# Attention heads on the two row halves of TensorE, block batches, keys as differences, and a rearranged convolution tail

## The diff under test

Queries and keys of a pair of heads lie on the two row halves (head a on partitions 64a to 64a+63), so matmuls have 64 rows, and TensorE's order alternates between the two heads. A score tile takes three matmuls (rounded by rounded, remaining by rounded, rounded by remaining), and a fourth with the maxima in the first two key tiles of a block; from the third on, the tile adds the product with the difference of keys to what stands in the same bank two tiles before. The products with V follow after all 8 steps and go to a score bank. The sums are kept by VectorE and GpSimd each in a tile of its own, and merged. The copies of queries and keys to the other half are gone. The first weights are loaded in parts. Six experts have tiles of their own; the first image's mix is made by VectorE alone; the 3x3 convolution takes six taps straight from hpad. The second image's pooled mean comes from sums of the attention's output, ahead of the projection. All orders are new tables, not shown in full.

```diff
-BATCH = 4
-TAPS = 5
+S_BANKS, R_BANKS = 4, 4
+TAPS = 6
+BATCH = KT
+WHOLE = 2
+SCORE_PARTS = [(kt, part) for kt in range(KT) for part in range(4 if kt < WHOLE else 3)]
+LANES = ("SSSSF" * 2 + "SSSF" * 6, "FF" + "SSSSF" * 2 + "SSSF" * 4 + "SSS" * 2)
+DVE_TILES = ((5, 7), (0, 3, 6, 7), (4, 7), (0, 1, 7), (0, 3), (3, 4, 6, 7), (3, 6, 7), (0, 1, 2, 3, 5))
+MERGE = ("pool", "pool", "pool", "dve", "pool", "dve", "dve", "none")
...
-        Q1 = sb("Q1", [P, HEADS, N], F32R)
...
+        q_hi = sb("q_hi", [P, PAIRS, N], F32R)
+        q_lo = sb("q_lo", [P, PAIRS, N], F32R)
+        k_hi = sb("k_hi", [P, PAIRS, N], F32R)
+        k_lo = sb("k_lo", [P, PAIRS, N], F32R)
+        kd_hi = sb("kd_hi", [P, PAIRS, N - WHOLE * P], F32R)
+        ex_early = sb("ex_early", [P, E - PAIRS, MIX])
...
+        def s_bank(g, kt, a):
+            return S[:, 2 * ((g + kt) % 2) + a, :]
+        def pv_bank(g):
+            return S[:, 2 * (g % 2), :]
+        def merge(eng, ops, g):
...
+            ops.tensor_tensor(psum_p[:, g % 2, :, :], psum_p[:, g % 2, :, :], psum_d[:, :, :], ALU.add).then_inc(block_summed, 1)
...
+            sp.wait_ge(x_loaded[0][2], 16)
+            for at in (0, C):
+                sp.dma_start(w_stage[:, :, at:at + P], wqkv[:, :, at:at + P]).then_inc(w_first_loaded, 16)
...
-            def copy_h(i):
...
+            def tap(i, k):
...
+                dy, dx = k % 3, k // 3 * 2
+                for hf in range(NH):
...
+                    last = nc.tensor.matmul(bank[own(hf), :], mixed[:, i, M1 + k * WID:M1 + k * WID + WID], src, start=(k == 0), stop=(k == TAPS - 1))
...
+            def fill(g, k, a, nh, q):
...
+                nc.tensor.matmul(place(("fill", 0, number)), q_hi[own(a), p, q0:q0 + P], k_hi[own(a), p, px(nh)],
+                                 start=True, stop=True).then_inc(max_filled, 1)
...
-                    nc.tensor.matmul(s_bank(s, a), K1[:, h, kt * P:kt * P + P], Q1[:, h, px(hf)], start=True, stop=False)
...
-                    nc.tensor.matmul(s_bank(s, a), K2[:, h, kt * P:kt * P + P], Q2[:, h, px(hf)], start=False,
-                                     stop=True).then_inc(s_done, 1)
+            def score(i, s, a, part):
...
+                before = 2 * (STEPS * i + s) + a - (2 if kt == 0 else 6 if kt == 1 else 4)
+                whole = kt < WHOLE
+                if part == 0:
+                    wait(pe, exp_done, before + 1)
+                    if kt == 1 and a == 0:
+                        wait(pe, o_saved, g)
...
+                high = k_hi[own(a), p, keys] if whole else kd_hi[own(a), p, keys.start - WHOLE * P:keys.stop - WHOLE * P]
+                if part == 0:
+                    last = nc.tensor.matmul(s_bank(g, kt, a), high, q_hi[own(a), p, px(hf)], start=whole, stop=False, skip_group_check=True)
+                elif part == 1:
+                    last = nc.tensor.matmul(s_bank(g, kt, a), k_lo[own(a), p, keys], q_hi[own(a), p, px(hf)], start=False, stop=False, skip_group_check=True)
+                elif part == 2:
+                    last = nc.tensor.matmul(s_bank(g, kt, a), high, q_lo[own(a), p, px(hf)], start=False, stop=not whole, skip_group_check=True)
+                else:
...
+                    last = nc.tensor.matmul(s_bank(g, kt, a), m_ones[own(a), :], m_row[own(a), b % 2, :], start=False, stop=True, skip_group_check=True)
...
+                    for slot in range(len(LANES[0]) if t < TURNS else 0):
+                        for a in range(2):
+                            if LANES[a][slot] == "F":
+                                if fills:
+                                    fill(*fills[filled_here])
+                                    filled_here += 1
+                            else:
+                                kt, part = SCORE_PARTS[in_lane[a]]
+                                score(i, BATCH * t + kt, a, part)
+                                in_lane[a] += 1
+                    for user in sides(i, t):
...
+                            for s in range(BATCH * t, BATCH * t + BATCH):
...
+                                pv(i, s)
...
+                nc.vector.tensor_tensor(kd[:, at.start - hf * HALF:at.stop - hf * HALF], k_plain[i][:, at],
+                                        k_plain[i][:, at.start - WHOLE * P:at.stop - WHOLE * P], ALU.subtract).then_inc(kd_set, 1)
...
+                    nc.vector.reduce_sum(pool_o[:, :], bank[:, 0:3 * CC].rearrange("p (c k) -> p c k", k=3), AX.X).then_inc(read["osum"], 1)
...
+                    nc.vector.tensor_tensor(pool2[:, :], pool_o[:, :], pool_base[:, :], ALU.add).then_inc(pooled, 1)
...
+            def mix(e):
...
+                    nc.vector.scalar_tensor_tensor(out=mixed[:, 0, :], in0=ex[e], scalar=rw[:, e:e + 1], in1=mixed[:, 0, :],
+                                                   op0=ALU.mult, op1=ALU.add).then_inc(mix_chain, 1)
```

More of the change, by code:

```diff
@@ L112 @@
[L112 to L128, removed]
-WORK = (
[L133 to L140, removed]
@@ new lines, with order_of_fills @@
+WHOLE = 2
+SCORE_PARTS = [(kt, part) for kt in range(KT) for part in range(4 if kt < WHOLE else 3)]
+LANES = ("SSSSF" * 2 + "SSSF" * 6, "FF" + "SSSSF" * 2 + "SSSF" * 4 + "SSS" * 2)
+FILLS = 2 * NH * QT
+def order_of_fills():
+    return [a for slot in range(len(LANES[0])) for a in range(2) if LANES[a][slot] == "F"]
+FILL_LANES = order_of_fills()
+EVEN_LANES = [0, 1] * (FILLS // 2)
+LAST_Z_AT = 6
+PAD_BY_POOL = ((), (0,))
+SIDE = (
[5 rows of a table added]
+     4: [("tap", 0, 0), ("tap", 0, 1), ("proj", 1, 0), ("last", 1, 0), ("osum", 1, 0), ("last", 1, 1), ("router", 1, 0), ("proj", 1, 1),
+     ("tap", 0, 2), ("tap", 0, 3), ("tap", 0, 4), ("tap", 0, 5), ("conv1", 1, 0), ("conv3", 0, 0), ("conv3", 0, 1), ("conv3", 0, 2),
+     ("conv3", 0, 3), ("tap", 1, 0), ("tap", 1, 1), ("tap", 1, 2), ("tap", 1, 3), ("tap", 1, 4), ("tap", 1, 5), ("conv3", 1, 0),
+     ("conv3", 1, 1), ("conv3", 1, 2), ("conv3", 1, 3)]},
+)
@@ L150 @@
 )
 POOL_WORK = (
[L155 to L159, removed]
-)
-DVE_ADDS = (frozenset([6, 11, 13, 14, 18, 19, 27, 28, 30]), frozenset([2, 3, 7, 13, 14, 15, 17, 18, 19, 21, 23, 25, 26, 27, 28, 29, 30, 31]))
+    {7: [("deviations", 1, 0)], 14: [("affine", 1, 0)], 16: [("split", 1, 0)], 19: [("split", 1, 1)], 22: [("kd", 1, 0)], 23: [("kd", 1, 2)],
+     27: [("norm", 0, 0)], 31: [("norm", 0, 1)]},
@@ L167 @@
+    {1: [("kd", 1, 4)], 2: [("norm", 0, 2)], 8: [("norm", 0, 3)], 10: [("kd", 1, 6)], 19: [("norm", 1, 0)], 22: [("norm", 1, 1)],
+     31: [("norm", 1, 2), ("padc", 1, 0)]},
+)
+DVE_TILES = ((5, 7), (0, 3, 6, 7), (4, 7), (0, 1, 7), (0, 3), (3, 4, 6, 7), (3, 6, 7), (0, 1, 2, 3, 5))
+ALONE = {7: 7}
+POOL_TILES = tuple(tuple(kt for kt in range(8) if kt not in mine and kt != ALONE.get(g)) for g, mine in enumerate(DVE_TILES))
+MERGE = ("pool", "pool", "pool", "dve", "pool", "dve", "dve", "none")
 LOADS = (
-    {4: [("row", 0, 1)], 6: [("row", 0, 2)], 17: [("v1", 0, 0), ("row", 0, 3)], 25: [("row", 1, 0)]},
@@ new lines, in sides, with plan, give @@
+        def sides(i, t):
+            return SIDE[i].get(t, [])
+        LAST_PV = 2 * ((BLOCKS * B - 1) % 2)
+        def plan():
+            ring = [("S", 2), ("R", 3), ("R", 2), ("S", 0), ("S", 1), ("S", 3), ("R", 0), ("R", 1)]
+            bank, before, held = {}, {}, {}
+            def give(user, banks):
+                at = banks.pop(0)
+                banks.append(at)
+                bank[user], before[user], held[at] = at, held.get(at), user
+            for user in [("gna", 0, 0), ("gnb", 0, 0)]:
+                give(user, ring)
+            for kind, f in PROLOGUE:
+                if kind == "fills":
+                    for k in range(2):
+                        give(("fill", 0, 2 * f + k), ring)
+                else:
+                    give((kind, 0, f), ring)
+            entry = dict(held)
+            ring = [at for at in ring if at[0] == "R"]
+            for i in range(B):
+                for t in range(TURNS):
+                    g = BLOCKS * i + t + 1
+                    for k in range(len(fills_of(g))):
+                        give(("fill", 0, FILLS * g + k), ring)
+                    for user in sides(i, t):
+                        if user[0] == "tap" and user[2] == 0:
+                            give(("conv2", user[1], 0), ring)
+                        if user == ("pv", B - 1, BLOCKS - 1):
+                            give(("z", B - 1, BLOCKS - 1), ring)
+                        elif user[0] not in ("pv", "tap", "last"):
+                            give(user, ring)
+            for n in range(S_BANKS):
+                held["S", n] = ("all", "PV" if n == LAST_PV else "S", 0)
+            ring = [("S", n) for n in range(S_BANKS) if n != LAST_PV] + ring + [("S", LAST_PV)]
+            for user in sides(B - 1, TURNS):
+                if user[0] == "last":
+                    for oc in range(CC) if user[2] == 0 else ():
+                        give(("plast", B - 1, oc), ring)
+                elif user[0] == "tap":
```

(252 more changed lines are left out.)

967 lines of the change are left out of this document (383 added, 584 removed), and 17 rows, old and new, of tables (ACT_WORK, FILL_BANKS, SIDE).

## The computation

```python
xn = group_norm(x, gn_w, gn_b)                       # 32 groups of 8 channels
q, k, v = split(einsum('oc,bchw->bohw', qkv_w, xn) + qkv_b)
attn = softmax(einsum('bhdm,bhdn->bhmn', q, k) / sqrt(64), axis=-1)
x = x + einsum('oc,bchw->bohw', proj_w, attn @ v) + proj_b
rw = sigmoid(x.mean(axis=(2, 3)) @ router_w.T + router_b)      # 8 gates per image
out = relu(bn(cond_conv(x, w1, rw)))                 # 1x1, 256 -> 64
out = relu(bn(cond_conv(out, w2, rw, padding=1)))    # 3x3, 64 -> 64
x = relu(bn(cond_conv(out, w3, rw)) + x)             # 1x1, 64 -> 256
```

## Where the time went without the edit

| | |
|---|---|
| time, median of 3 (lowest to highest) | 261.98 us (261.92 to 262.92) |
| span of the profiled execution, slowest core (all cores) | 260.5 us (257.5 to 260.5) |
| TensorE busy | 237.8 us, 91% |
| VectorE, ScalarE, GpSimd busy | 189.0, 135.8, 118.4 us |
| TensorE busy from 60 to 220 us | 157.5 of 160 us |
| VectorE busy from 60 to 220 us | 118.2 of 160 us |
| mean granted TensorE clock of the cores | 0.990 to 0.998 |

### Its profile

How to read it: one execution, slowest core, us unless ns; L and a number is a source line. 1 busy time by engine, 2 the same in 40 slices (tenths; PEclk the granted TensorE clock), 3 DMA queues, 4 the chain that set the end, 5 groups by cost and what they waited for, 6 DMA issues and landing times.

```text
span 260.5 us, 3170 instructions; the slowest of 8 cores (257.5 to 260.5 us)
## 1 busy us (share of the span) xinstructions
PE 237.8 (91%) x1032; PEld 135.9 (52%) x1032; DVE 189.0 (73%) x312; ACT 135.8 (52%) x247; POOL 118.4 (45%) x83
## 2 busy tenths in 40 slices
PE   2579989989999999999999999999999989999771
PEld 0437756637556565748484746564544534363220
DVE  1497879899696979643788785774879647577954
ACT  1178237716597755547375716254847625601715
POOL 8392302961969240697068029574655650300000
PEclk9999999999999999999999999999999999999997
DMA  6904006410100330201026310061364621291175
GB/s 151 294 2 106 15 0 161 125 41 4 40 1 1 81 123 3 81 1 43 1 63 173 92 42 0 0 154 51 111 191 115 171 93 42 61 239 55 21 189 201
DMA packets 12512, 21.74 MB, mean 83 GB/s; under 512 B 3472, under 2 KB 3664, under 8 KB 12496
## 3 DMA queue, kind: packets, MB, share of 16 engines
q1 hardware_dynamic: 12496, 21.54, 29.7%
HBM read 12.94 MB, written 2.13 MB: 58 GB/s over the span
## 4 chain that ended last, share of the span: by engine, by line
PE 65%; issue 12%; DMA 6%; ACT 6%; POOL 4%; DVE 4%; SPq 1%; POOLq 0%; ACTq 0%
PE PV L884 17%; PE S L865 10%; PE R L836 9%; PE S L868 9%; PE R L712 8%; DMA prob<-in_wqkv_dram 3%; PE S L712 3%; PE R L764 3%; PE PV L712 2%; PE R L852 2%; POOL psum_p L390 2%; DMA hrow<-hpad 2%; POOL o L637 1%; ACT prob L983 1%; DMA ex<-in_experts_dram 1%
## 5 line engine op out<-in xcount | busy, mean ns | idle before, releaser
L1143 DVE TENSOR_REDUCE mx<-R 128x1 f32<-128x512 f32 x106 | 68.2, 681 | 28.3 <-PE R L836 27.1
L983 ACT ACTIVATE prob<-S 128x512 f32<-128x512 f32 x128 | 68.4, 596 | 30.8 <-PE S L868 29.2
L390 POOL TENSOR_TENSOR psum_p<-psum_p,prob 128x1024 f32<-128x1024 f32 x23 | 54.8, 2383 | 35.9 <-DVE psum_p L390 33.5
L884 PE MATMUL PV<-prob,V 128*64 128x512 f32 x256 | 58.7, 598 | 0.0
L865 PE MATMUL S<-Q,K 128*128 128x512 f32 x128 | 54.1, 423 | 1.6 <-ACT prob L983 1.6
L868 PE MATMUL S<-Q,K 128*128 128x512 f32 x128 | 50.4, 393 | 0.0
L390 DVE TENSOR_TENSOR psum_p<-psum_p,prob 128x1024 f32<-128x1024 f32 x25 | 34.3, 1371 | 8.7 <-POOL psum_p L390 5.7
L836 PE MATMUL R<-K,Q 128*128 128x512 f32 x106 | 33.7, 399 | 1.1 <-DVE Q L1165 1.1
L865 PEld LDWEIGHTS S<-Q,K 128*128 128x128 f32 x128 | 24.0, 187 | 20.4 <-issue 10.1
L884 PEld LDWEIGHTS PV<-prob,V 128*64 128x64 f32 x256 | 17.0, 136 | 33.4 <-issue 30.3
L868 PEld LDWEIGHTS S<-Q,K 128*128 128x128 f32 x128 | 24.1, 188 | 4.0 <-issue 0.5
(11 more groups left out here) (189 smaller groups left out, 307.5 us busy)
## 6 DMA issues: line engine op xcount, KB each, us to landing
ex<-in_experts_dram SPq DMA_DIRECT2D x10, 352.0 KB, 3.6
xin<-in_x_dram SPq DMA_DIRECT2D x12, 256.0 KB, 4.5
K<-K SPq DMA_DIRECT2D x16, 128.0 KB, 2.3
Q<-Q SPq DMA_DIRECT2D x16, 128.0 KB, 2.2
rz<-z_dram SPq DMA_DIRECT2D x14, 128.0 KB, 3.2
out_dram<-y SPq DMA_DIRECT2D x6, 256.0 KB, 3.1
prob<-in_experts_dram SPq DMA_DIRECT2D x4, 352.0 KB, 5.6
V<-v_next SPq DMA_DIRECT2D x2, 512.0 KB, 3.6
```

Of the source, the lines that this page charges most:

```text
L390: ops.tensor_tensor(acc, first_in, prob[:, s % PBUF, :, :], ALU.add).then_inc(add_done, 1)
L884: last = nc.tensor.matmul(PV[own(a), :], V[:, b // NH, kt, a * D:a * D + D], prob[:, s % PBUF, a, :], start=(kt == 0), stop=(kt == KT - 1))
L983: nc.scalar.activation(prob[:, s % PBUF, a, :], s_bank(s, a), ACT.Exp, scale=D ** -0.5).then_inc(exp_done, 1)
L1143: nc.vector.reduce_max(mx[:, b % 2, nh, m:m + 1], R[:, fill_bank(i, b, m, nh), :], AX.X).then_inc(max_read, 1)
```

## Timing with the edit

Faster: a run takes 8.6% less time than it did.

The changed kernel takes 240.08 us (median of 4, 239.69 to 240.20) beside 262.45 us (261.92 to 263.38): a ratio of 0.9145, 95% interval 0.9115 to 0.9175, or 22.4 us less. In some executions cores of one die run at a lower granted clock and the time is about 2% longer; these are left out everywhere.

What follows compares the result with a forecast made beforehand. The prediction took the middle to be as long as TensorE's matmuls, with maxima and exponentials limiting the gain. 262 - 16 (middle) - 5 (end) - 1 (start) = 240 us; it named 241, 8 times in 10 between 232 and 254 us.

Steps and rivals of the forecast that it cites:

- The step that forecast this: Score and fill matmuls: two heads on different row halves run side by side, as the last convolution's 1.12 and 1.13 us suggested.
- slots of 0.23 us: Scores and fills of a block: 48 x 0.23 = 11.0 us become 34 x 0.23 = 7.8 us, 26 us saved over 8 blocks.
- What came back: Middle: TensorE waits for maxima and exponentials, score stretch 9.1 us, so 1.3 us a block given back, 10 us in all.
- sums of 10.9 and 9.5 us: Per block: 16 maxima x 0.68 us and 16 exponentials x 0.60 us, both longer than the 7.8 us of matmuls.
- The middle: 16 us forecast: Middle, taken as long as its matmuls: 26 us saved by paired slots, 10 us given back, 16 us gained.
- The end: 5 us forecast: End: copy gone and gates earlier, less about 4 us for a sixth tap and taps no longer hidden; 5 us gained.
- the second image's gates come 4 us earlier: End of the kernel: the gates come some 4 us earlier, part of the 5 us gained there.
- The 4.6 us copy of the shifted map: End: this copy, 4.6 us on the chain, goes, part of the 5 us gained there.
- The start: 1 us forecast: Start: the weights' load of 7.95 us is split, but second-image and difference-key work fills the prologue; 1 us gained.
- The strongest counter-case: Middle: 64-row pairs take 0.33 us a slot, VectorE's queue adds 1 us a block; about 266 us; slower by over 0.5%: 0.09.

## Afterwards

### Why the prediction was right on the time, and where its terms were off

**The cause.** The kernel is 22 us faster because matmuls of the two heads now run side by side on the two row halves of TensorE. With the same number of matmuls, order, banks and waits, but both heads on one half (the second head's scores left out), the kernel took 288.6 us in place of 239.5 us, more than the 263.2 us before the change. The step that forecast this, that a pair of 64-row matmuls takes the 0.23 us of one, as the last convolution's pairs suggested, held: where no reader holds them, both start together and the next pair follows 0.23 us later. (The convolution's rows list each float32 matmul as two records, so they compared one matmul with a pair, and not two with four; what they say of pairing is the same.) The Trainium skill says in "TensorE: Matmul & The Clock Gate", section "The mechanism", that matmuls on different row groups overlap and start some 4 ns apart; the trace agrees, with starts within 10 ns on the fast float32 path where neither half waits.

**Which part of it pays.** The prediction counted a block's scores and fills in slots of 0.23 us (one matmul, or one pair): 34 in place of 48, 6 of the 14 saved by key differences and 8 by the fills, which now share the array with another matmul. The two parts are not worth the same. With the differences undone (40 slots) the kernel still took 241.7 us: the differences are worth 2.1 us, net of the work that makes them, and the rest of the change 21.5 of the 23.6 us on that chip. In that run's trace the scores and fills of the middle (from the first score matmul to the last product with V) take 74.4 us in 312 slots, 19.0 us less than before the change. By count, an estimate from these traces, 50 fewer slots for the fills (56 in place of 106) are 11.5 us of it; the other 7.5 us are waits and switches of TensorE, which fell from 10.1 to 2.6 us. What the new orders alone would have given the old kernel was not tried, so the 7.5 us are not shown to come from the pairs. The score matmuls themselves gain no slot by the halves: two 128-row matmuls a head before, 32 slots a block, and 32 slots as four 64-row matmuls a head in pairs.

**What came back.** The prediction put the time of a block's scores and fills at 9.1 us in place of 7.8 us, because 16 maxima at 0.68 us and 16 exponentials at 0.60 us last longer than the matmuls. Measured: 8.96 us on average in the seven blocks with fills. For the maxima the mechanism is shown: with maxima over half the columns it fell to 8.45 us and the time to 235.5 us. That the exponentials hold it there was not varied by a run, but the trace says so. The last block has no fills; its 26 slots would take 6.0 us and took 8.3 us, while ScalarE made 12 of its 16 exponentials, one every 0.5 us without a gap:

```profile
181.78 5.99 ACT L1016 ACTIVATE prob<-S 128x512 f32<-128x512 f32 x12 [0.60 <-PE S L933]
```

In the same way 14 maxima in a row took 8.45 us, 0.60 us each. So the prediction's sums of 10.9 and 9.5 us are too long for instructions that overlap: by these steps 16 maxima take 9.7 us and 16 exponentials 8.0 us, and some of them fall behind the scores. The Trainium skill warns in "TensorEngine Tiling (Array Packing)", section "PSUM Bottleneck", that tiling speeds up TensorE but not the copying out of PSUM, which may become the bottleneck after a fourfold speedup. The trace agrees, here already with pairs: shorter maxima, which read PSUM, gave 4.0 us.

**The middle: 16 us forecast, 19.7 us measured.** Two errors in the term partly offset each other. It saved 14 slots in each of 8 blocks, but the fills of the first block and six of the second's lay ahead of the middle: the middle held 362 matmuls of 0.23 us, 83.3 us, and now holds 264 slots, 60.7 us, 22.5 us less and not 26. And it treated the old middle as gapless, since TensorE read 98% busy: the old scores and fills took 93.3 us, so 10.1 us of waits and switches were hidden in overlapping records. The new ones take 72.4 us, 11.7 us over their slots. Only 1.6 us came back on balance, not 10.

The changed middle also loses about 1.6 us to the clock on the slowest core. In its last block TensorE stands idle 1.34 us for a merged sum and 1.40 us ahead of the first image's first convolution; the granted clock is then 0.52, the lower of its two levels (1.2 GHz), and that convolution takes 3.49 us, where the second image's takes 1.89 us at a granted clock of 1.00:

```profile
190.12 0.64 PE L816 MATMUL R<-psum_p,ones 128*32 128x256 f32 x8 [1.34 <-DVE psum_p L428]
192.16 3.49 PE L849 MATMUL R<-xin,mixed 128*64 128x512 f32 x8 [1.40 <-issue]
...
218.64 1.89 PE L849 MATMUL S<-x,mixed 128*64 128x512 f32 x8
```

The clock fell there on four cores, which are the four slowest (237.2 to 238.4 us), and not on the other four (234.4 to 236.1 us), which stood idle about as long at the same two places (1.0 and 1.4 us); in the middle of the old kernel it fell on no core.

**The end: 5 us forecast, 0.5 us lost.** This is the step that failed. The prediction had the second image's gates come 4 us earlier: they came 9.6 us after the last product with V, as late as before (9.7 us). Moving the router ahead of most of the projection, in a run that reordered the end alone, brought them 2.1 us forward, but the second image's first convolution did not move (218.65 beside 218.64 us): TensorE is full up to it. TensorE has the same projection as before, a sixth tap (one shifted matmul step of the 3x3 convolution) for the first image and the matmul for the pooled mean, and the convolution starts 13.6 us after the last product with V, before 12.9 us. The 4.6 us copy of the shifted map did leave the chain, and six taps took its place, in the chain of waits after:

```profile
222.65 0.57 DVE mixed L1315
...
223.36 5.38 PE R L874 x24
```

From the start of that convolution to the end of its taps the kernel is 1.5 us faster (10.1 beside 11.6 us), and the stretch behind it is 1.3 us slower, where the split last store lies.

**The start: 1 us forecast, 2.9 us measured.** The first matmul that needs weights starts at 14.35 us in place of 15.03 us. The extra work that now fills the start is not the second image's, as the prediction had it, but three more query and key jobs of the first image, besides the differences; a pair of fills takes 0.43 us in place of 0.66 us, and the scores start at 38.4 us in place of 41.3 us. The traces show two more terms that the prediction did not have. A wait of 1.06 us for the remaining part of the input, at 17 us in the old kernel, is gone. And two matmuls of 512 columns take 0.85 us up to 21.7 us in the old kernel, and only up to 17.9 us in the new one (granted clock 0.51, 1.2 GHz), then 0.47 us in both; the granted clock of 1.00 in the old kernel's row for its start does not fit these times. The change also puts 24 small warm-up matmuls ahead of them in place of two. What share each has was not tried.

**The sum.** The forecast of 241 us beside 240.1 us is closer than its terms: the middle gave 3.7 us more than forecast, the start 1.9 us more and the end 5.5 us less, so that the errors cancel, which is luck. The strongest counter-case, 64-row pairs that take 0.33 us a slot and a kernel of 266 us, was ruled out by the same starts.

### What to carry to other kernels

Contractions of 64 rows belong in pairs on the two row halves, alternating in program order: here TensorE did two in the time of one (0.23 us), and that includes matmuls that only help, such as rough scores for a maximum. Ask next which reader of the banks holds the shortened stretch, since work taken from TensorE beyond that point is worth little: six slots of fourteen gave 2.1 us. And a removed transfer shortens an end only if nothing in program order fills its place; count the engine's own work up to the waiting instruction first.

### What the runs showed of the hardware

Pairing was full on the fast float32 path: 0.23 us a pair and 0.23 us a single matmul, although each needs its own weight load, recorded at 183 to 185 ns.

A maximum over 512 columns took 676 ns and one over 256 columns 421 ns, so half the columns saved 38%. Maxima in a row ended one every 0.60 us and exponentials (614 ns on average) one every 0.5 us: the readers' rate is faster than the duration of one suggests.

The last store in two halves took longer from issue to landing than one whole store did. Of the DMA issues (KB each, us to landing), the kernel after has

```profile
out_dram<-o SPq DMA_DIRECT2D x2, 128.0 KB, 3.4
```

and the kernel before

```profile
out_dram<-o SPq DMA_DIRECT2D x1, 256.0 KB, 2.3
```

That was read from the two traces; the store was not put back alone.
